# Ternary signs in a decoder's first self-attention: both comparisons on VectorE instead of one on GpSimd and one on VectorE

**Profile.** One profiled execution on the slowest core, in us unless ns is written; L12 is line 12 of the kernel. 1 busy time (PEld: TensorE's weight loads), 2 busy tenths in 40 slices (PEclk: granted clock), 3 DMA queues, 4 the chain that ended last, 5 costly groups with the idle time before them and its releaser, 6 DMA issues. The chain is left out here.

```text
span 2480.8 us, 40854 instructions
## 1 busy us (share of the span) xinstructions
PE 2112.8 (85%) x15401; PEld 1798.0 (72%) x15408; DVE 1604.9 (65%) x3643; ACT 1218.5 (49%) x3223; POOL 817.8 (33%) x834
## 2 busy tenths in 40 slices
PE   6999999368888887679997878999999999984897
PEld 5888888357777776557776768888988888872454
DVE  3666666636666665458875655567677676774798
ACT  3555555246666665223443324445555554332397
POOL 2444434366666665234442111111111112220012
PEclk8999999679999998789998989999999999997999
DMA  4111111200000000341001012224324322101001
GB/s 162 43 57 45 46 61 60 81 5 5 9 5 5 5 1 1 123 141 33 29 26 47 1 62 104 90 86 145 115 86 149 114 79 82 71 7 68 1 26 43
DMA packets 50874, 143.95 MB, mean 58 GB/s; under 512 B 4588, under 2 KB 15853, under 8 KB 45688
## 3 DMA queue, kind: packets, MB, share of 16 engines
q1 hardware_dynamic: 50680, 141.34, 16.1%
HBM read 111.95 MB, written 29.36 MB: 57 GB/s over the span
## 5 line engine op out<-in xcount | busy, mean ns | idle before, releaser
L2022 POOL TENSOR_TENSOR x_probs<-x_probs,x_total 128x512 f32<-128x512 f32 x128 | 133.2, 1041 | 588.4 <-DVE x_total L1992 588.2
L1943 ACT ACTIVATE x_probs<-x_probs,x_nmax 128x256 f32<-128x256 f32 x256 | 128.3, 502 | 259.2 <-DVE x_nmax L1982 259.2
L599 PE MATMUL banks<-x_probsT_hi,x_V_hi 128*128 128x256 f32 x512 | 159.0, 310 | 47.1 <-DVE x_probsT_lo L139 47.1
L139 DVE TENSOR_TENSOR x_probsT_lo<-banks,x_probsT_hi 128x512 fp32r<-128x512 f32 x256 | 165.1, 674 | 47.2 <-ACT x_probsT_hi L133 46.8
L599 PE MATMUL banks<-x_turned,x_wq_hi 128*128 128x256 f32 x1024 | 185.1, 282 | 9.8 <-DVE x_turned L139 9.8
L133 ACT ACTIVATE x_probsT_hi<-banks 128x512 fp32r<-128x512 f32 x256 | 143.2, 603 | 90.3 <-PE banks L1877 83.5
L897 POOL TENSOR_TENSOR x_probs<-x_probs,x_total 128x960 f32<-128x960 f32 (+1 forms) x128 | 130.4, 1040 | 161.0 <-DVE x_total L1047 161.0
L1005 ACT ACTIVATE x_probs<-banks,x_nmax 128x240 f32<-128x240 f32 x256 | 114.4, 459 | 140.3 <-DVE x_nmax L1035 140.2
L599 PEld LDWEIGHTS banks<-x_turned,x_wq_hi 128*128 128x128 f32 x1024 | 156.9, 189 | 11.0 <-DVE x_turned L139 11.0
L599 PE MATMUL banks<-x_probsT_lo,x_V_hi 128*128 128x256 f32 x512 | 153.0, 299 | 0.0
L599 PE MATMUL banks<-x_probsT_hi,x_V_lo 128*128 128x256 f32 x512 | 152.8, 298 | 0.0
(11 more groups left out here) (450 smaller groups left out, 7204.4 us busy)
## 6 DMA issues: line engine op xcount, KB each, us to landing
x_turned<-x_parked SPq DMA_DIRECT2D x24, 1536.0 KB, 6.6
x_parked<-x_turned SPq DMA_DIRECT2D x8, 1536.0 KB, 5.8
x_raw_q<-in_L_xattn_Wq_dram SPq DMA_DIRECT2D x5, 1024.0 KB, 5.3
x_raw_o<-in_L_xattn_Wo_dram SPq DMA_DIRECT2D x5, 1024.0 KB, 8.5
x_all<-in_x_dram SPq DMA_DIRECT2D x2, 2048.0 KB, 18.1
a_sign_raw<-in_L_ffn_W_g_dram SPq DMA_DIRECT2D x8, 512.0 KB, 3.7
f_parked<-a_sign_turned SPq DMA_DIRECT2D x16, 256.0 KB, 2.4
a_sign_raw<-in_L_ffn_W_u_dram SPq DMA_DIRECT2D x8, 512.0 KB, 3.8
```

Of the source, the lines that this page charges most:

```text
L139: return eng.tensor_tensor(out, in_, high.bitcast(F32), ALU.subtract)
L599: ins = eng.matmul(out, lhs, rhs, start=start and n == 0, stop=stop and n == len(steps) - 1)
L1943: ins = eng.activation(probs[t][r][:, j, :], probs[t][r][:, j, :], ACT.Exp, bias=nmax[:, t, r, j:j + 1], accum_out=total[:, t, r, j:j + 1])
L2022: eng.tensor_tensor(probs[t][r][:, :, :], probs[t][r][:, :, :], total[:, t, r, :].unsqueeze(2).to_broadcast([P, 2, S]), ALU.mult).then_inc ...
```

**Old kernel.**

| | before |
|---|---|
| runs, us | 2474.43, 2478.99, 2481.12 |
| profiled execution, us | 2482.61 |
| its span from first to last instruction, us | 2480.8 |
| PE busy, us (share of the span) | 2112.8 (85%) |
| DVE busy | 1604.9 (65%) |
| ACT busy | 1218.5 (49%) |
| POOL busy | 817.8 (33%) |
| GpSimd's comparison (L586) | 24 instructions, 66.6 us between 30 and 430 us |

**Computes.**

```
q, k, v = heads(x @ wq.T), heads(x @ wk.T), heads(x @ wv.T)
scores = where(ki > qi, -inf, einsum('bhqd,bhkd->bhqk', q, k) * scale)
e = exp(scores - scores.max(-1)); attn = e @ v / (e.sum(-1) + 1e-8)
x = layernorm(x + attn @ wo.T)
```

```
ternary_matmul = lambda x, w: x @ sign(w).T
g = silu(ternary_matmul(xq, W_g)); u = ternary_matmul(xq, W_u)
out = ternary_matmul(g * u, W_d)
```

**Modification.** GpSimd's part of `stake` goes. VectorE makes both comparisons, one behind the other, and takes over the two waits that GpSimd had: for the piece's load, and for the transposes of the previous piece, which read `sign_of`. The semaphore `positive` stays, but VectorE now raises it and waits for it itself. The tables `order` and `banks`, and the code of TensorE, ScalarE and SyncE, stay as they are.

```diff
@@ VectorE
                 if kind == "stake":
-                    eng.wait_ge(signs.positive, plan.done("staken", b, "stake", *a))
+                    n, = a
+                    count = plan.done("staken", b, "stake", n)
+                    eng.wait_ge(signs.loaded, 16 * count)
+                    if (done := plan.done("full", *((b, "sturn", n - 1) if n else (b.plus(-1), "sturn", 2)))) is not None:
+                        eng.wait_ge(full, done)
+                    eng.tensor_scalar(sign_of[:, :], sign_raw[:, :], 0.0, None, ALU.is_gt).then_inc(signs.positive, 1)
+                    eng.wait_ge(signs.positive, count)
                     eng.scalar_tensor_tensor(sign_of[:, :], sign_raw[:, :], 0.0, sign_of[:, :], ALU.is_lt, ALU.subtract,
                                              reverse1=True).then_inc(signs.signed, 1)
@@ GpSimd
-                if kind == "stake":
-                    n, = a
-                    eng.wait_ge(signs.loaded, 16 * plan.done("staken", b, "stake", n))
-                    if (done := plan.done("full", *((b, "sturn", n - 1) if n else (b.plus(-1), "sturn", 2)))) is not None:
-                        eng.wait_ge(full, done)
-                    eng.tensor_scalar(sign_of[:, :], sign_raw[:, :], 0.0, None, ALU.is_gt).then_inc(signs.positive, 1)
```

**Predicted.** TensorE bounds the stage, except 2.33 us of waits per batch at piece 2. Seven batches at 2.05 us plus 0.9 for batch 0 make 15.2 us, giving 2464 us from the runs' median of 2479.0; range 2457 to 2478.

**After the run.** The edit saved 0.53% of the run time.

The changed kernel took 2469.92 us in the median of 16 runs (2464.28 to 2473.30), the kernel before 2482.28 us in the median of 16 (2474.43 to 2487.32). The ratio is 0.9947 with a 95% interval of 0.9937 to 0.9957: 0.53% faster, some 13 us. The span of the profiled execution fell from 2480.8 to 2467.4 us. Against the 2478.99 us of the three runs that the prediction started from, 0.9947 makes 2465.9; it had said 2464.

The account below looks back on a forecast made before the run.

Parts of the forecast that it names:

- TensorE's idle time lies at piece 2, with one origin: TensorE's 2.33 idle us per 51.4 us batch all lie around piece 2, from GpSimd's late comparison.
- The new comparison costs 0.7 us: VectorE's added 128x1024 comparison takes 0.7 us alone, up to 1.1 at piece 2, held by GpSimd's multiplication.
- the sum: Whole stage: seven batches at 2.05 us plus about 0.9 us in batch 0, 15.2 us gained.
- Signs 2.05 us earlier, a batch of 49.3 us: At piece 2 the signs are done at 172.4 instead of 174.44; a batch then repeats every 49.3 us.
- TensorE's own work allows just that much: At piece 2 TensorE gains 2.04 of its 2.32 us of waits; 0.1 us stays behind the exp, plus 0.18.
- Pieces 0 and 1 are free: Piece 0's signs come 0.7 us earlier, worth nothing; piece 1's come 0.75 us later, with 0.95 us left.
- Batch 7 gives 2.05 us: In the last batch TensorE waits 3.97 us for the same chain behind the signs; 2.05 us are gained.
- Batch 0 gives 0.9 us: First batch, piece 2: a 1.69 us delay on VectorE goes, 0.75 us is added; about 0.9 us gained.
- the rival in which the gain stops at ScalarE: Piece 1's store lands when it did, so ScalarE's copy still starts at 179.53: 2479 us, chance 0.11.
- The moved collision: GpSimd's multiplication starts between VectorE's two comparisons and holds the second: 0.68 us gained a batch, 2473.5 us, chance 0.07.

Follow-up runs that it names:

- twice as much: The changed kernel, with VectorE making the first comparison of pieces 0 and 1 twice: ratio 0.9952 to the kernel before.
- the changed kernel with the swap: The changed kernel, with the store of piece 1 issued ahead of the next batch's first load in SyncE's queue: ratio 0.9917 to the kernel before.
- the kernel with pieces 0 and 1 alone: The kernel before, with VectorE making both comparisons of pieces 0 and 1 only, piece 2 still shared with GpSimd: ratio 0.9996.
- the kernel with both orders: The kernel before, with GpSimd's comparison of piece 2 earlier and piece 1's store ahead of the next load: 2456.28 us, ratio 0.9903.
- the order of GpSimd alone: The kernel before, with GpSimd's comparison of piece 2 moved behind its multiplication of unit (1, 0): ratio 0.9915.

**Why the prediction was right.**

- **TensorE's idle time lies at piece 2, with one origin.** Right: with that piece alone changed the waits go (0.9951), with the others alone they stay (0.9996). One reading was off: the wait of 0.36 us was put down to probsT_lo, done at 180.28, but the earlier trace rows names GpSimd's multiplication, which ended at 177.51 + 3.07 = 180.58. It goes back to the same signs, as the root ahead of it waits for statistics that come behind them on VectorE.
- **The new comparison costs 0.7 us.** It takes 0.68 us where nothing is beside it and 1.15 at piece 2, where it was held, as assumed (1.18 in batch 1; 1.75 in batch 7, where VectorE comes to it 0.6 us sooner after the multiplication's start). The Trainium skill's page "SBUF — State Buffer", section "Who interferes with whom", says that where a VectorE and a GpSimd instruction need the same pair of SBUF ports, the second is fully blocked until the first is done. This case's trace agrees but for 0.13 us: the comparison ended 0.55 us behind GpSimd's multiplication, and its full length is 0.68. By that rule 1.85 us were to be gained, and the sum had 2.05; 2.03 were gained.
- **Signs 2.05 us earlier, a batch of 49.3 us.** From the end of the max to the signs it is 4.36 us before and 2.33 us now: 2.03 us. A batch went from 51.4 to 49.4 us.
- **TensorE's own work allows just that much.** This step was wrong, and it didn't matter here. 0.1 us were to stay of the wait behind the exp, and 0.61 stayed: TensorE came there earlier than was worked out. The limit was not 2.33 us of idle time but 3.1 us (last section). The forecast was saved by the chain through VectorE and the store, which allowed 2.03.
- **Pieces 0 and 1 are free.** Right; twice as much is free too.
- **Batch 7 gives 2.05 us.** Right, in two parts. At the transposes of its piece 1 the changed kernel was ahead by 418.91 - 405.36 = 13.55 us, and behind the long wait of the earlier trace rows by 439.10 - 423.50 = 15.60. That wait itself went only from 3.97 to 2.92 us; the other 1.0 us went at the wait for x_all.

```profile
423.50 1.04 PE L459 MATMUL banks<-ident,a_probs 128*128 128x128 f32 x4 [2.92 <-POOL a_probs L591]
```

- **Batch 0 gives 0.9 us.** Wrong, it gave nothing: TensorE's score starts there at 79.34, and at 79.36 in the kernel before. The step that failed is that the store was taken to land earlier with the signs. The signs of piece 2 came 0.6 us earlier and the load went out at 71.19 instead of 71.76, but it landed at 76.03 instead of 76.07, and the store behind it at 76.70 instead of 76.72. ScalarE's copy could not move, as in the rival in which the gain stops at ScalarE:

```profile
76.78 1.02 ACT L518 ACTIVATE a_sign_turned<-banks 128x1024 bf16<-128x1024 bf16 x1 [3.28 <-DMA f_parked<-a_sign_turned]
```

```profile
79.34 0.38 PE L445 MATMUL banks<-causal,ident 128*128 128x128 bf16 x4 [2.27 <-ACT a_probs L525]
```

  With the store ahead of the load, in the changed kernel with the swap, this wait is gone and score starts at 78.76. Why this load took 4.84 us is open; in the ten kernels the same load took between 3.7 and 5.7 us.
- **The moved collision.** In batch 0 piece 1 it came as feared, and in no other batch: GpSimd's multiplication began while L544 ran, and L546 began while the multiplication ran. The multiplication took 1.42 us, against 1.04 with nothing beside it, and L546 1.95, against 1.23. In the kernel before, VectorE's half came first there: it took 1.20 us and the multiplication 1.93. So either engine can hold the other, and the one that comes second is the longer.

```profile
58.63 0.68 DVE L544 TENSOR_SCALAR a_sign_of<-a_sign_raw 128x1024 bf16<-128x1024 f32 x1
59.34 1.95 DVE L546 SCALAR_TENSOR_TENSOR a_sign_of<-a_sign_raw,a_sign_of 128x1024 bf16<-128x1024 f32 x1
```

```profile
58.79 1.42 POOL L591 TENSOR_TENSOR a_probs<-a_probs,a_total 128x512 f32<-128x512 f32 x1 [6.43 <-DVE a_total L561]
```

  In the kernel before:

```profile
58.53 1.20 DVE L540 SCALAR_TENSOR_TENSOR a_sign_of<-a_sign_raw,a_sign_of 128x1024 bf16<-128x1024 f32 x1
```

```profile
58.70 1.93 POOL L591 TENSOR_TENSOR a_probs<-a_probs,a_total 128x512 f32<-128x512 f32 x1 [3.71 <-DVE a_total L555]
```

- **What the sum left out.** The sum said 15.2 us, the two spans differ by 13.4, and in between the profiles differ by more. The last `out` of the stage, L480 behind the wait for x_all, starts at 462.69 before and at 444.00 now, 18.7 us earlier. Two parts of that are TensorE's clock. The tail of the stage, from the same transposes on, took 19.64 us before at a mean granted clock of 0.83, in part at the lower level of 1.2 GHz, and 16.83 now at the full 2.4 GHz: 2.8 us. And from piece 1 of batch 6 to that of batch 7 the kernel before took 53.21 us at a mean granted clock of 0.97, where the batch ahead of it took 51.62 at the full clock: 1.6 us. The other 14.3 us are what the sum has without its 0.9 for batch 0. Rows in the columns of the earlier trace rows, of the kernel before:

```profile
314.08:365.70 51.62, 49.12 (x453) 44.09 (x449) 34.14 (x59) 28.68 (x91) 21.59 (x15) 1.00 0.18 63
365.70:418.91 53.21, 50.66 (x452) 45.63 (x449) 34.14 (x59) 28.67 (x91) 21.59 (x15) 0.97 0.17 59
...
446.36:466.00 19.64, 16.06 (x85) 13.42 (x84) 5.33 (x12) 2.83 (x6) 2.67 (x3) 0.83 0.00 1
...
1390.44:1432.18 41.74, 34.94 (x261) 32.17 (x260) 29.95 (x63) 15.76 (x36) 4.74 (x12) 1.00 0.00 1
```

  And of the changed one:

```profile
430.47:447.30 16.83, 13.30 (x84) 11.18 (x84) 5.28 (x12) 2.57 (x6) 2.68 (x3) 1.00 0.00 1
1373.18:1419.25 46.07, 39.23 (x261) 35.92 (x260) 29.94 (x63) 15.75 (x36) 4.90 (x12) 0.89 0.00 1
```

  Behind the stage, where nothing was edited, the changed kernel loses 5.3 us of its lead. The last pair of rows is the same stretch of the second layer's self-attention, with 261 matmul rows in both; here the change is the one with the lower clock, and takes 4.3 us longer. Neither follows the edits. From the last `out` of the stage to the end the ten profiles take between 2018.1 us (before, the shortest) and 2025.6; the change has 2023.4. The tail was some 3 us shorter than before also in the kernel with pieces 0 and 1 alone, whose batches are as before. So both are taken for scatter between executions; what sets the clock's dips in one execution was not tried.

**What to carry to other kernels.**

Before work is moved off an engine, look whether it only came too late there: the same comparison, over 6 us earlier in GpSimd's idle time, gained more than giving it to VectorE. An added instruction is priced at its place: 0.7 us on VectorE cost nothing at two pieces and their full length at the third. And where several waits end in one place, follow each to its own releaser: here two ways led from one late result, through a bank and through a store in a queue, and the second stayed when the first was gone.

**What the runs showed that was not expected.**

TensorE's idle time understates what its waits cost. Its busy time in one batch, from one piece 2 to the next, is 49.13 us in the kernel before, and 48.26 us in the kernel with both orders, for the same instructions at the same clock:

```profile
175.69:227.15 51.46, 49.13 (x448) 44.09 (x449) 34.13 (x60) 28.68 (x92) 21.58 (x15) 1.00 0.14 47
```

```profile
170.52:218.78 48.26, 48.26 (x451) 44.15 (x450) 32.79 (x60) 28.72 (x91) 21.63 (x16) 1.00 0.15 51
```

Matmuls overlap in the rows: in the kernel before two of L480 start at 168.41 and 168.64 and are listed with 0.39 and 0.40 us. The profile models a matmul's end, and the one in front of a wait counts as busy until that end, though the next could have started sooner. Start to start, from the last transposes to the matmuls of k, TensorE's weight loads stand 0.85 us apart before and 0.11 us with the change and the swap. That is 0.74 us less, where the idle time says 0.47. Summed over the place it is 51.4 - 48.3 = 3.1 us a batch, against 2.33 of idle time. So what the order of GpSimd alone gained, 2.7 us a batch, was above what the idle time seemed to allow.
